# A logit of the edge sums as the maximum of two sums from TensorE, its clamp behind the exponential, and the mixing work behind the weighting

### What does this kernel compute?

```python
# layer 0 (1 head; self loops added)          # layer 1 (8 heads of 32)
e = leaky_relu(a_src[src] + a_dst[dst], 0.2)   # e = leaky_relu(a1[src] + a2[dst], 0.2)
emax = segment_max(e, dst)                     # m = segment_max(e, dst)
ex = exp(e - emax[dst])                        # ex = exp(e - m[dst])
denom = segment_sum(ex, dst)                   # s = segment_sum(ex, dst)
alpha = ex / denom[dst]                        # alpha = ex / s[dst]
agg = segment_sum(alpha[:, None] * xp[src], dst)
```

### What was edited?

The node terms are stored in another form: instead of the reach a and the bound m of a node, the pieces now hold a - m and 0.2a - m. The logit is then the larger of (s + (a - m)) and (0.2s + (0.2a - m)), s being the source term. TensorE accumulates the three pieces in PSUM with twelve matmuls a step where it had four, each a third as wide; the reduction on VectorE is gone. The clamp at 0 leaves VectorE: the weight is min(exp(z), 1) inside the weighting instruction, and with eight heads ScalarE makes the copy for the denominator as exp(-relu(-z)), in one more instruction. VectorE's wait for the gathered rows moves ahead of `mark`, and its mixing work moves behind `weigh`.

```diff
--- before.py
+++ after.py
@@ -611,7 +611,6 @@
         oneT = sb("_oneT", [P, 2, BLOCK], BF16)
         parts = sb("_parts", [P, NT, 3 * 2 * H], BF16)
         stage = sb("_stage", [P, 4, 3 * 2 * H], BF16)
-        near = sb("_near", [128, 2, BW, 2 * H])
         if H == 1:
             won = sb("_won", [128, 2, BW, P])
         else:
@@ -619,13 +618,14 @@
         ident = sb("_ident", [128, 128], BF16)
         flat = msg[:, :, :, :].rearrange("p a w x -> p (a w x)") if H > 1 else None
         early = (won if H == 1 else msg)[0:P, :, :, :].rearrange("p a w x -> p (a w x)")
-        rest = early[:, 0:NT * 2 * H].rearrange("p (t x) -> p t x", t=NT)
+        rest, whole = [early[:, i * NT * 2 * H:(i + 1) * NT * 2 * H].rearrange("p (t x) -> p t x", t=NT) for i in range(2)]
         z = sb("_z", [128, 2, BW, H])
         y = sb("_y", [128, 2, BW, H])
+        below = sb("_below", [128, 2, BW, H])
         gathered = [sem(f"_gathered{r}") for r in range(R)]
-        landed, freed, split, split_chain, marked, turned, kept, scored, zchain, zed, exped, weighed, summed, added = [
-            sem(n) for n in ("_landed", "_freed", "_split", "_split_chain", "_marked", "_turned", "_kept", "_scored", "_zchain", "_zed",
-                             "_exped", "_weighed", "_summed", "_added")]
+        landed, freed, split, split_chain, marked, turned, kept, scored, branched, zed, exped, bounded, weighed, summed, added = [
+            sem(n) for n in ("_landed", "_freed", "_split", "_split_chain", "_marked", "_turned", "_kept", "_scored", "_branched", "_zed",
+                             "_exped", "_bounded", "_weighed", "_summed", "_added")]
         ends_set, laid, ready = sem("_ends_set"), sem("_laid"), sem("_ready")
         side = side_of(c)
         if H == 1:
@@ -638,7 +638,7 @@
         turn_bank, sum_banks = m.bank[0], m.bank[2:4]
         ends = m.bank[6][:, 0:NBLK * BW]
         wts = m.bank[6][:, NBLK * BW:NBLK * BW + 2 * BW * H].rearrange("p (s w h) -> p s w h", s=2, w=BW)
-        scores_of = [m.bank[1][:, i * BW * 6 * H:(i + 1) * BW * 6 * H].rearrange("p (w x) -> p w x", w=BW) for i in (0, 1)]
+        scores_of = [m.bank[1][:, i * BW * 2 * H:(i + 1) * BW * 2 * H].rearrange("p (w x) -> p w x", w=BW) for i in (0, 1)]
 
         def valid(p):
             return 0 <= p < STEPS
@@ -706,10 +706,11 @@
                 def scores(p):
                     pe.wait_ge(kept, p + 1)
                     if p >= 1:
-                        pe.wait_ge(zchain, 4 * p - 3)
+                        pe.wait_ge(branched, 2 * p)
                     for w in range(BW):
-                        ins = pe.matmul(scores_of[p % 2][:, w, :], oneT[:, p % 2, w * 128:(w + 1) * 128],
-                                        stage[:, p % 4, :], start=True, stop=True)
+                        for c in range(3):
+                            ins = pe.matmul(scores_of[p % 2][:, w, :], oneT[:, p % 2, w * 128:(w + 1) * 128],
+                                            stage[:, p % 4, c * 2 * H:(c + 1) * 2 * H], start=(c == 0), stop=(c == 2))
                     ins.then_inc(scored, 1)
 
                 def turn(p):
@@ -751,9 +752,11 @@
                         if p >= 2:
                             a.wait_ge(weighed, p - 1)
                         a.activation(wts[:, p % 2, :, :], z[:, p % 2, :, :], ACT.Exp).then_inc(exped, 1)
+                        a.activation(below[:, p % 2, :, :], z[:, p % 2, :, :], ACT.Relu, scale=-1.0).then_inc(bounded, 1)
                         if p >= 2:
                             a.wait_ge(summed, p - 1)
-                        a.activation(msg[:, p % 2, :, D:D + H], z[:, p % 2, :, :], ACT.Exp).then_inc(laid, 1)
+                        a.wait_ge(bounded, p + 1)
+                        a.activation(msg[:, p % 2, :, D:D + H], below[:, p % 2, :, :], ACT.Exp, scale=-1.0).then_inc(laid, 1)
 
                 def keep(p):
                     tile = tile_of(p)
@@ -786,12 +789,14 @@
                     k.link(v.tensor_tensor(self_z[:, :, :], m.acc[:, :, D:D + 1], m.adm[:, :, 0:1], ALU.add))
                     k.link(v.scalar_tensor_tensor(self_z[:, :, :], self_z[:, :, :], SLOPE, self_z[:, :, :], ALU.mult, ALU.max))
                     v.tensor_tensor(self_z[:, :, :], self_z[:, :, :], m.adm[:, :, 1:2], ALU.subtract).then_inc(self_zed, 1)
-                whole = m.adm[:, :, 0:2 * H]
+                reach, top = m.adm[:, :, 0:H], m.adm[:, :, H:2 * H]
                 piece = [parts[:, :, i * 2 * H:(i + 1) * 2 * H] for i in range(3)]
                 k = Chain(v, split_chain, 0)
                 k.link(v.tensor_copy(ident[:, :], m.ident[:, :]))
-                k.link(v.tensor_copy(piece[0], whole))
-                k.link(v.tensor_tensor(rest[:, :, :], whole, piece[0], ALU.subtract))
+                k.link(v.tensor_tensor(whole[:, :, 0:H], reach, top, ALU.subtract))
+                k.link(v.scalar_tensor_tensor(whole[:, :, H:2 * H], reach, SLOPE, top, ALU.mult, ALU.subtract))
+                k.link(v.tensor_copy(piece[0], whole[:, :, :]))
+                k.link(v.tensor_tensor(rest[:, :, :], whole[:, :, :], piece[0], ALU.subtract))
                 k.link(v.tensor_copy(piece[1], rest[:, :, :]))
                 k.link(v.tensor_tensor(rest[:, :, :], rest[:, :, :], piece[1], ALU.subtract))
                 v.tensor_copy(piece[2], rest[:, :, :]).then_inc(split, 1)
@@ -820,43 +825,37 @@
                     if H == 1:
                         if p >= 2:
                             v.wait_ge(summed, p - 1)
-                        v.tensor_tensor(won[:, p % 2, :, :], one[:, p % O, :, :], wts[:, p % 2, :, :].to_broadcast([128, BW, P]),
-                                        ALU.mult).then_inc(weighed, 1)
+                        v.scalar_tensor_tensor(won[:, p % 2, :, :], wts[:, p % 2, :, :].to_broadcast([128, BW, P]), 1.0,
+                                               one[:, p % O, :, :], ALU.min, ALU.mult).then_inc(weighed, 1)
                     else:
-                        v.tensor_tensor(msg[:, p % 2, :, 0:D].rearrange("p w (h x) -> p w h x", h=H),
-                                        rows_of(p, 0, D).rearrange("p w (h x) -> p w h x", h=H),
-                                        wts[:, p % 2, :, :].unsqueeze(3).to_broadcast([128, BW, H, D // H]),
-                                        ALU.mult).then_inc(weighed, 1)
+                        v.scalar_tensor_tensor(msg[:, p % 2, :, 0:D].rearrange("p w (h x) -> p w h x", h=H),
+                                               wts[:, p % 2, :, :].unsqueeze(3).to_broadcast([128, BW, H, D // H]), 1.0,
+                                               rows_of(p, 0, D).rearrange("p w (h x) -> p w h x", h=H),
+                                               ALU.min, ALU.mult).then_inc(weighed, 1)
 
                 for i in range(STEPS + 5):
                     p, p3, p5 = i, i - 3, i - 5
                     zq, yq = z[:, p3 % 2, :, :], y[:, p3 % 2, :, :]
                     if valid(p3):
+                        here = rows_of(p3, D, D + H)
+                        v.wait_ge(ready, p3 + 1)
                         v.wait_ge(scored, p3 + 1)
-                        v.tensor_reduce(near[:, p3 % 2, :, :], scores_of[p3 % 2].rearrange("p w (c x) -> p w x c", c=3),
-                                        AX.X, ALU.add).then_inc(zchain, 1)
+                        if H > 1 and p3 >= 2:
+                            v.wait_ge(laid, p3 - 1)
+                        v.tensor_tensor(zq, here, scores_of[p3 % 2][:, :, 0:H], ALU.add).then_inc(branched, 1)
+                        v.scalar_tensor_tensor(yq, here, SLOPE, scores_of[p3 % 2][:, :, H:2 * H], ALU.mult, ALU.add).then_inc(branched, 1)
                     if valid(p):
                         mark(p)
                     if valid(p3):
-                        here = rows_of(p3, D, D + H)
-                        v.wait_ge(ready, p3 + 1)
-                        v.wait_ge(zchain, 4 * p3 + 1)
-                        if H > 1 and p3 >= 2:
-                            v.wait_ge(laid, p3 - 1)
-                        v.tensor_tensor(zq, here, near[:, p3 % 2, :, 0:H], ALU.add).then_inc(zchain, 1)
-                        v.wait_ge(zchain, 4 * p3 + 2)
-                        v.scalar_tensor_tensor(yq, zq, SLOPE, zq, ALU.mult, ALU.max).then_inc(zchain, 1)
-                        v.wait_ge(zchain, 4 * p3 + 3)
-                        v.tensor_tensor(zq, yq, near[:, p3 % 2, :, H:2 * H], ALU.subtract).then_inc(zchain, 1)
-                        v.wait_ge(zchain, 4 * p3 + 4)
-                        v.tensor_scalar(zq, zq, 0.0, None, ALU.min).then_inc(zed, 1)
+                        v.wait_ge(branched, 2 * p3 + 2)
+                        v.tensor_tensor(zq, zq, yq, ALU.max).then_inc(zed, 1)
                     if valid(p5):
                         add(p5)
                     if H > 1 and OWN * i < NT:
                         v.memset(m.acc[:, OWN * i:min(OWN * (i + 1), NT), 0:W], 0.0).then_inc(own_in, OWN)
```

(2 more changed lines are left out.)

### What did one profiled run look like?

One profiled execution on the slowest core, in us unless ns is written; L12 is line 12 of the kernel. 1 busy time (PEld: TensorE's weight loads), 2 busy tenths in 40 slices (PEclk: granted clock), 3 DMA queues, 4 the chain that ended last, 5 costly groups with the idle time before them and its releaser, 6 DMA issues. The chain is left out here.

```text
span 1848.8 us, 33348 instructions
## 1 busy us (share of the span) xinstructions
PE 1520.8 (82%) x9468; PEld 1263.0 (68%) x9468; DVE 1159.5 (63%) x3311; ACT 644.4 (35%) x2160; POOL 1009.8 (55%) x1093
## 2 busy tenths in 40 slices
PE   5488898888988968999945887888888867899991
PEld 4366666677775657999823775776667656799991
DVE  7588887766775663222174987789888888412114
ACT  4422222223324553332234434443323236432330
POOL 4477777777771003555403777777777732255540
PEclk9699999999998979999967999999999995999996
DMA  6533343333440056677563444444444303677767
GB/s 139 147 107 105 104 107 105 106 107 108 107 107 21 1 191 197 212 210 212 161 161 101 109 109 109 110 109 109 108 109 109 107 24 114 198 216 210 209 191 217
DMA packets 148022, 244.17 MB, mean 132 GB/s; under 512 B 53398, under 2 KB 83397, under 8 KB 147587
## 3 DMA queue, kind: packets, MB, share of 16 engines
q0 software_dynamic: 48384, 134.19, 26.6%
q1 hardware_dynamic: 97335, 106.27, 19.8%
q10 hardware_dynamic: 2124, 1.54, 0.4%
HBM read 210.48 MB, written 31.21 MB: 131 GB/s over the span
## 5 line engine op out<-in xcount | busy, mean ns | idle before, releaser
L683 POOL DMA_INDIRECT es_rows<-table,eall x784 | 746.4, 952 | 326.3 <-issue 238.2
L703 PE MATMUL bank<-es_msg,es_one 128*125 128x264 f32 x976 | 256.7, 408 | 75.7 <-DVE es_msg L826 75.7
L703 PE MATMUL bank<-es_rows,es_won 128*125 x976 | 262.8, 415 | 47.3 <-DVE es_won L823 47.3
L703 PEld LDWEIGHTS bank<-es_msg,es_one 128*125 128x125 f32 x976 | 178.8, 193 | 113.1 <-DVE es_msg L826 84.5
L1407 DVE TENSOR_TENSOR xT<-bank,xT 128x256 f32<-128x256 f32 x112 | 47.5, 424 | 327.5 <-PE bank L1258 327.5
L703 PEld LDWEIGHTS bank<-es_rows,es_won 128*125 128x125 f32 x976 | 186.5, 201 | 80.0 <-issue 52.2
L766 ACT ACTIVATE es_oneT<-bank 125x512 bf16<-125x512 f32 x244 | 144.2, 591 | 266.3 <-PE bank L722 264.0
L1301 ACT ACTIVATE xT<-bank,ffn_b1s 128x128 f32<-128x128 f32 x448 | 128.1, 369 | 299.7 <-PE bank L1248 299.7
L1248 PE MATMUL bank<-ffn_xbT,ffn_w 128*128 128x128 f32 x1792 | 219.5, 276 | 0.0
L1258 PE MATMUL bank<-ffn_w,xT 128*128 x896 | 211.7, 379 | 0.0
L1248 PEld LDWEIGHTS bank<-ffn_xbT,ffn_w 128*128 128x128 f32 x1792 | 210.3, 193 | 0.1
(11 more groups left out here) (448 smaller groups left out, 2331.2 us busy)
## 6 DMA issues: line engine op xcount, KB each, us to landing
ffn_w<-in_L_ffn_W SPq DMA_DIRECT2D x112, 512.0 KB
es_rows<-table,eall POOLq DMA_INDIRECT x784
ffn_w<-yrows SPq DMA_DIRECT2D x16, 560.0 KB
ffn_w<-in_L_ffn_W SPq DMA_DIRECT2D x2, 4096.0 KB
xrows<-acc SPq DMA_DIRECT2D x10, 560.0 KB
table<-acc SPq DMA_DIRECT2D x5, 577.5 KB
table<-acc SPq DMA_DIRECT2D x5, 564.4 KB
xT<-yrows SPq DMA_DIRECT2D x4, 560.0 KB
```

Source lines behind the costliest of these rows:

```text
L683: pool.indirect_dma_start(rows[:, q % R, w, :], None, m.table[H], bass.IndirectOffsetOnAxis(ap=m.eall[:, at:at + 1], axis=0)).then_inc(gat ...
L703: ins = pe.matmul(sum_banks[p % 2][0:P, 0:W], left, right, start=(w == 0), stop=(w == BW - 1))
```

### What were the times without the change?

| What | Value |
| --- | --- |
| Time, median of three | 1849.54 us |
| Profiled execution: its time, its span | 1850.46 us, 1848.8 us |
| Busy: PE, VectorE, ScalarE, GpSimd | 82%, 63%, 35%, 55% |
| es0: first gather, last gather, last `add` start | 68.8, 560.63, 568.84 us |
| es1: first gather, last gather, last `add` start | 995.11, 1486.00, 1512.23 us |
| es1, VectorE mixing L2150 starts, one in two steps | 1457.14, 1465.63, 1474.13 us |
| es1, VectorE `add` starts in steps without mixing | 1493.20, 1496.41, 1499.62 us |
| ScalarE L762 held by a block's landing, 200 to 480 us | 75.2 us |
| The same, 1000 to 1300 us, and 1300 to 1400 us | 66.5 us, 2.2 us |
| TensorE busy in 200 to 350 us, in 1440 to 1486 us | 127.29 us, 38.57 us |

### Did it help?

Faster: a run takes 0.91% less time than it did.

The kernel after takes 1834.14 us, the median of four executions (1833.22 to 1834.66), beside 1850.05 us before (four executions, 1849.04 to 1850.73). The ratio is 0.9909, with a 95% interval of 0.9895 to 0.9923: 15.9 us less. The forecast was 7 us less, 1842.5 us, and the measured time lies at the lower edge of its range, 1834 to 1852 us.

A forecast was written before the change was run, and what follows sets the result against it. GpSimd's gathers pace both stages; es1's end is paced by VectorE, then TensorE at about 8.2 us a pair. Gains of 5 to 6 us over 20 pairs plus 1 to 2 us make 7 us less: 1842.5 us, range 1834 to 1852.

The forecast's parts named there:

- nothing is to be had in es0: One-head edge-sum stage: its last add starts 8 us after the last gather, so no gain there.
- about 17 are backlog: End of es1: of 26 us after the last gather, some 9 stay; 17 are backlog growing 8.5 us per two steps.
- The reduction and the chain operation: VectorE work removed per step: 0.27 us of pitch and 0.22 us, leaving VectorE needing 6.5 to 7 us per pair.
- the one term of its sum that does lie in the loop: VectorE's 0.99 us wait for ScalarE in each mixing pass of es1, which the change was to remove.
- its other term for VectorE: The reduction (0.27 us) and one chain operation (0.22 us) taken from VectorE per step.
- the price of a small matmul: TensorE, eight more per step: estimated 0.06 us each, 0.5 us a step, 1.0 a pair.
- about 8.2 us per pair: End of es1, TensorE taking over as bound: 8.5 - 1.24 idle + 1.0 for added matmuls.
- The forecast's strongest way to a slower kernel: Small matmul at 0.1 us: TensorE needs 8.9 us a pair, es0 backlogs too, 1859 us; slower by over 0.2%: 0.15.
- 20 pairs at 0.3 us: Mixing passes at the end of es1: over 20 pairs, a gain of 5 to 6 us.
- The eight steps behind it: Steps without mixing at the end of es1, 3.2 us each before: another 1 to 2 us gained.

### Why was the prediction wrong in its size?

**The main cause of the measured outcome.** In the last 230 us of the eight-head edge-sum stage (es1), from where its mixing branch makes its output, the pace before was a closed loop over three engines that work in program order: weighting, sums, scores, mixing matmuls, turn, ScalarE's copy and tanh, VectorE's mixing work, weighting. It took 8.50 us for two steps (a pair). GpSimd's gathers, 1.25 us each, deliver a pair in 8.0 us on the average (392 gathers for 122 steps), faster than that (from 1320 us on nobody waited for a landing), so a backlog grew, and the stage ended 26.2 us after its last gather. Moving VectorE's mixing work, 1.00 us, behind the weighting took it out of the loop and put 0.34 us of the exponential in. Done alone, this brings the pair to 7.70 us, es1 from 517.1 to 502.7 us and the time from 1849.2 to 1837.1 us; the whole change has 7.90 us, 499.6 us and 1834.14 us (1850.05 before, in its own comparison). The backlog is gone, and the stage ends 8.7 us after its last gather, near the 7.8 us of the one-head stage.

**Right: where the gain could lie.** The forecast said that GpSimd's gathers pace both stages, that nothing is to be had in es0, and that of the 26 us at the end of es1 about 17 are backlog. The gathers kept their 0.95 us and 0.30 us of issue, es0 took 500.6 us after 500.1, and 17.5 us is what es1 lost. The forecast then let the change win back only 7 of these 17.

**Wrong: what sets the pace.** The forecast read VectorE as the bound, because it waited only 0.99 us per pair, and added up its work. The logit work taken from it (the change without the move of the mixing work) makes the kernel slower, 1853.44 us beside 1849.2, with the pair at 8.70 us: VectorE waits for the tanh 2.6 us instead of 0.99 us. The reduction and the chain operation, counted as 0.5 us a step, were worth nothing in the mixing passes. The 0.99 us wait was one link of a loop, and the sign of one: a step later TensorE waited 1.24 us for VectorE in turn. That the forecast had the direction right rests on the one term of its sum that does lie in the loop, that wait, which the move takes away; its other term for VectorE, alone, would have had the wrong sign.

**Wrong: TensorE as the next bound, and the price of a small matmul in it.** The forecast took 8.5 - 1.24 + 1.0, about 8.2 us per pair: TensorE's work with its idle time filled and sixteen more small matmuls at 0.06 us. The kernel after has 7.90 us. Two errors of unequal size went into the 8.2. The larger is the price. It was put at 0.06 us with its weight load, in part from a group with outputs 128 columns wide, and is 0.025 us at 16 columns: four hold the next matmul up for 0.11 us, twelve for 0.31 us. Sixteen cost 0.4 us and not 1.0, which alone brings the sum to 7.66 us. The Trainium skill, "TensorE: Matmul & The Clock Gate", section "Wait — 56ns, not 53.3ns?", says that start-to-start never drops below about 25 ns however small the matmul is; the traces agree, 0.20 us for eight. The forecast's strongest way to a slower kernel, 0.1 us each, was four times too dear.

The smaller is the mechanism. 7.66 us is indeed TensorE's work per pair in the kernel after, but it waits 0.24 us for VectorE in each pair, and the loop's 7.90 us is the pace. Idle time can't be filled at will. With twelve score matmuls in the kernel before, TensorE had 0.40 us more per pair; the half that lies in the loop raised the pair by its full 0.20 us, to 8.70 us and more, and the time to 1857.21 us, with over 1 us of TensorE's idle time beside it. In the same way ScalarE's copy done twice, 0.63 us more on an engine that is busy 37%, took the kernel after from 7.90 to 8.53 us per pair and to 1851.83 us.

**Mis-sized: the number of passes and the end.** The forecast counted 20 pairs at 0.3 us, 5 to 6 us. The stretch with mixing output has 24, and with the pair 0.6 us shorter it went from 204.0 to 190.2 us, 13.8 us less. The eight steps behind it were to give 1 to 2 us and gave 4.3 (28.6 to 24.3). There the mixing work is over, VectorE does set the pace before (busy 18.09 of the 19 us from 1484 us on, with no wait for another engine), and the logit part helps: alone it brings them to 24.4 us, while the order alone leaves them at 29.9. Ahead of the mixing stretch, where landings hold the pace, nothing is won (284.5 and 285.1 us).

**What the parts are worth.** The order alone gives 12.1 us; the whole change gives 15.9. The remaining 3.8 us between two separate comparisons are not secured by the medians, whose ratio intervals overlap (0.9918 to 0.9951 and 0.9895 to 0.9923). es1 in the profiles points the same way, 502.7 and 499.6 us, one execution each, and shows where: in the mixing stretch the logit part costs 1.5 us (188.7 to 190.2), in the end it gives 5.6 (29.9 to 24.3). That the part loses alone and gains with the move agrees with the 8.0 us at which the gathers deliver a pair: a loop longer by 0.20 us costs in full above it (8.50 to 8.70) and little below it (7.70 to 7.90), where landings are waited for in either kernel. How much of its gain belongs to the clamp, the maximum or the earlier wait for the rows was not taken apart.

**Why a wait of ScalarE reaches the weighting.** In these traces no ScalarE or VectorE instruction overtakes one ahead of it: the tanh begins only behind the copy, the exponential behind the tanh. The Trainium skill, "TensorE: Matmul & The Clock Gate", section "Architectural detail: the array is 16× 32×32, not 1× 128×128", calls ScalarE and VectorE strict FIFO. By that rule, and the trace agrees, the weighting could not pass the mixing work ahead of it while that waited for the tanh. The move gave VectorE another order, not less to wait for: it now stands 1.99 us for the exponential in such a pass, where it stood 0.99 us for the tanh.

### What carries over to other kernels?

When two or more engines each show a short wait in the same stretch, follow one dependency around until it closes on itself and add the start-to-start distances; if the sum is the measured pace, that loop is the bound, and no engine's busy time or idle time is. Then only what lies in the loop counts: work outside it wins nothing when taken away and costs nothing when added, as long as its engine still waits somewhere in the turn, a cheap engine's work inside it is paid in full, and work that nobody in the loop needs goes behind the instruction that closes the loop. Measure what a gain can be at most first, here the distance from the last gather to the end beyond that of the stage without backlog: a pace that falls below what the gathers deliver gives no more.

### What did the runs show that was not expected?

A weight load of 128 columns and a matmul of 16 columns in bf16 together cost 0.025 us for each one more in a row, so cutting four score matmuls into twelve costs TensorE 0.20 us a step, less than the 0.35 us of VectorE's reduction over the three pieces, which it makes needless. In the mixing passes it is still the worse bargain, since the matmuls lie in the loop and the reduction did not.

The pace of GpSimd hardly felt what its consumers did: from the first to the last gather of es1 it took 490.9 us before and 491.0 after, and 491.4 to 492.8 us in the four other kernels, while the stage's length went from 499.6 to 524.2 us. But the backlog has a limit, the ring of 8 slots. In the two slowest kernels it filled up near the end: one gather waited 2.5 us for a slot, at 1480 us, in the kernel with twelve score matmuls as in that with the logit part alone, whose timeline has

```profile
1483.96 0.94 POOL L683 DMA_INDIRECT es_rows<-table,eall  x1 [2.48 <-SPq L672]
```

A backlog that lasted longer would have slowed the gathers themselves.
